# Gating of twelve operations in two slots, the mixed activations' low part on VectorE, and projection waits by pair

## The diff under test

The gating is done in slots 0 and 1: the two largest logits and their places come from `max` and `max_index`, ScalarE takes the exponential of the logit with a bias, and the additions of the first two pairs follow in slot 1, the others up to the fourth one slot earlier or in the same slot each. The subtraction that makes the low part of the mixed activations leaves GpSimd for VectorE, one slot behind its product. TensorE waits for the low part of each pair of chunks just before the matmuls that read it, and no longer for two pairs at once.

```diff
--- before.py
+++ after.py
@@ -20,6 +20,7 @@
 F32 = mybir.dt.float32
 F32R = mybir.dt.float32r
 U8 = mybir.dt.uint8
+U32 = mybir.dt.uint32
 
 P = 128
 NEG_INF = -1.0e9
@@ -41,12 +42,13 @@
 VALUES_AT = {22: 0, 6: 1}
 MIX_AT = {23: (0, 0), 24: (0, 1), 25: (0, 2), 26: (0, 3),
           7: (1, 0), 8: (1, 1), 9: (1, 2), 10: (1, 3)}
+MIX_LO_AT = {k + 1: job for k, job in MIX_AT.items()}
 PROJECT_AT = {27: [(0, 0)], 28: [(0, 1)], 30: [(1, 0), (1, 1)],
               11: [(2, 0)], 12: [(2, 1)], 14: [(3, 0), (3, 1)]}
 Y_AT = {29: 0, 31: 1, 13: 2, 15: 3}
 STATS_SLOT, NORM_SLOT, H_T_SLOT = 1, 3, 5
-GATES_1_SLOT, GATES_2_SLOT, GATES_3_SLOT = 0, 1, 2
-ADD_AT = {0: (), 1: (), 2: (0, 1), 3: (2, 3), 4: (4,), 5: (5,), 6: (6,), 7: (7,)}
+GATES_1_SLOT, GATES_3_SLOT = 0, 1
+ADD_AT = {0: (), 1: (0, 1), 2: (2,), 3: (3,), 4: (4,), 5: (5,), 6: (6,), 7: (7,)}
 
 
 class Seq:
@@ -732,14 +734,15 @@
     p_sum = [sb(f"p_sum{p}", [P, 1]) for p in range(2)]
     p_inv = [sb(f"p_inv{p}", [P, 1]) for p in range(2)]
     logit = sb("logit", [P, E])
-    rank = sb("rank", [P, E])
-    pick1 = sb("pick1", [P, E])
-    picks = sb("picks", [P, E])
-    other = sb("other", [P, E])
-    active = sb("active", [P, E])
-    chosen = picks
-    gate_in, gate_exp = other, rank
-    g1 = sb("g1", [P, 8])
+    weight = sb("weight", [P, E])
+    gate_exp = sb("gate_exp", [P, E])
+    top = sb("top", [P, 8])
+    top_at = sb("top_at", [P, 8], U32)
+    spare = sb("spare", [P, 2])
+    gate_bias = sb("gate_bias", [P, 1])
+    none_open = sb("none_open", [P, 1])
+    gate_sum = sb("gate_sum", [P, 1])
+    gate_inv = sb("gate_inv", [P, 1])
 
     psQ = [ps(f"psQ{k}") for k in range(4)]
     psT = [ps(f"psT{k}") for k in range(2)]
@@ -950,13 +953,6 @@
                         rw = RW[:, i, :].unsqueeze(1).broadcast_to([P, 2, E])
                         inv = p_inv[i % 2][:].unsqueeze(2).broadcast_to([P, 2, E])
                         pool.tensor_tensor(twice, rw, inv, ALU.mult).then_inc(gates_divided, 1)
-                    if attn and k in MIX_AT:
-                        h, u = MIX_AT[k]
-                        pool.wait_ge(mix_hi, 2 * TILES * ab + 4 * h + u + 1)
-                        pair_of = slice(2 * u, 2 * u + 2)
-                        pool.tensor_tensor(mixedT[1][:, pair_of, :], mixed_f[u % 2][:],
-                                           mixedT[0][:, pair_of, :].bitcast(F32), ALU.subtract).then_inc(mix_lo, 1)
-
             bodies(pool, body, [])
 
         @block.scalar
@@ -971,7 +967,7 @@
 
             def gate(t):
                 act.wait_ge(gate_in_ready, t + 1)
-                act.activation(gate_exp[:], gate_in[:], ACT.Exp).then_inc(gate_exp_ready, 1)
+                act.activation(gate_exp[:], logit[:], ACT.Exp, bias=gate_bias[:, 0:1]).then_inc(gate_exp_ready, 1)
 
             copy_h(0, 0)
 
@@ -1036,7 +1032,7 @@
                         h = VALUES_AT[k]
                         act.wait_ge(valued, 2 * ab + h + 1)
                         act.activation(attT[h][:], psM[:, 0:2 * P], ACT.Copy).then_inc(attT_out, 1)
-                    if qkv and g == GATES_2_SLOT:
+                    if qkv and g == GATES_1_SLOT:
                         gate(t)
 
             bodies(act, body, [(moves, MOVES)])
@@ -1071,44 +1067,32 @@
 
             def read_logits(t, p):
                 dve.wait_ge(norm_done, t + 1)
-                link(dve.scalar_tensor_tensor(out=logit[:], in0=psQ[0][:, 0:E], scalar=pow_out[p][:, 1:2],
-                                              in1=neg_sig[:], op0=ALU.mult, op1=ALU.add))
-
-            def gates_1():
-
-                link(dve.tensor_reduce(g1[:, 0:1], logit[:], AX.X, ALU.max))
-                link(dve.scalar_tensor_tensor(out=rank[:], in0=logit[:], scalar=g1[:, 0:1], in1=rev[:],
-                                              op0=ALU.is_equal, op1=ALU.mult))
-                link(dve.tensor_reduce(g1[:, 1:2], rank[:], AX.X, ALU.max))
-                link(dve.tensor_scalar(pick1[:], rev[:], g1[:, 1:2], None, ALU.is_equal))
-                link(dve.scalar_tensor_tensor(out=other[:], in0=pick1[:], scalar=CAUSAL_FILL, in1=logit[:],
-                                              op0=ALU.mult, op1=ALU.add))
-                link(dve.tensor_reduce(g1[:, 2:3], other[:], AX.X, ALU.max))
-
-            def gates_2(t):
-
-                link(dve.scalar_tensor_tensor(out=rank[:], in0=other[:], scalar=g1[:, 2:3], in1=rev[:],
-                                              op0=ALU.is_equal, op1=ALU.mult))
-                link(dve.tensor_reduce(g1[:, 3:4], rank[:], AX.X, ALU.max))
-                dve.tensor_scalar(active[:], logit[:], 0.0, None, ALU.is_gt)
-                dve.tensor_scalar(g1[:, 4:5], g1[:, 0:1], 0.0, None, ALU.is_le)
-
-                dve.tensor_scalar(g1[:, 5:6], g1[:, 0:1], -1.0, 0.0, ALU.mult, ALU.min)
-                link(dve.scalar_tensor_tensor(out=picks[:], in0=rev[:], scalar=g1[:, 3:4], in1=pick1[:],
-                                              op0=ALU.is_equal, op1=ALU.add))
-                dve.tensor_scalar(gate_in[:], logit[:], 0.0, g1[:, 5:6], ALU.max, ALU.add).then_inc(gate_in_ready, 1)
-                link(dve.scalar_tensor_tensor(out=chosen[:], in0=picks[:], scalar=g1[:, 4:5], in1=active[:],
-                                              op0=ALU.mult, op1=ALU.add))
+                dve.scalar_tensor_tensor(out=logit[:], in0=psQ[0][:, 0:E], scalar=pow_out[p][:, 1:2],
+                                         in1=neg_sig[:], op0=ALU.mult, op1=ALU.add)
+                dve.drain()
+
+            def gates_1(t):
+
+                link(dve.max(top[:], logit[:]))
+                dve.tensor_scalar(gate_bias[:], top[:, 0:1], -1.0, 0.0, ALU.mult, ALU.min).then_inc(gate_in_ready, 1)
+                dve.max_index(top_at[:], top[:], logit[:])
+                link(dve.tensor_scalar(none_open[:], top[:, 0:1], 0.0, -1.0, ALU.is_le, ALU.mult))
+
+                link(dve.tensor_scalar(spare[:], top_at[:, 0:2], -float(E), none_open[:, 0:1], ALU.add, ALU.mult))
 
             def gates_3(t, j):
 
                 dve.wait_ge(gate_exp_ready, t + 1)
-                link(dve.tensor_tensor(chosen[:], chosen[:], gate_exp[:], ALU.mult))
-                link(dve.tensor_reduce(g1[:, 6:7], chosen[:], AX.X, ALU.add))
-                link(dve.reciprocal(g1[:, 7:8], g1[:, 6:7]))
+                link(dve.scalar_tensor_tensor(out=weight[:], in0=logit[:], scalar=0.0, in1=gate_exp[:],
+                                              op0=ALU.is_gt, op1=ALU.mult))
+                for n in range(2):
+                    link(dve.scalar_tensor_tensor(out=weight[:], in0=rev[:], scalar=spare[:, n:n + 1], in1=weight[:],
+                                                  op0=ALU.is_equal, op1=ALU.add))
+                link(dve.tensor_reduce(gate_sum[:], weight[:], AX.X, ALU.add))
+                link(dve.reciprocal(gate_inv[:], gate_sum[:]))
                 if not isinstance(t, int) or t >= TILES:
                     dve.wait_ge(gates_divided, t - TILES + 1)
-                dve.tensor_scalar(RW[:, j, :], chosen[:], g1[:, 7:8], None, ALU.mult).then_inc(rw_ready, 1)
+                dve.tensor_scalar(RW[:, j, :], weight[:], gate_inv[:, 0:1], None, ALU.mult).then_inc(rw_ready, 1)
 
             row_stats(0)
             normalise(0, 0)
@@ -1138,9 +1122,7 @@
                     if qkv and g == GATES_1_SLOT:
                         dve.wait_ge(qkv_summed, SLOTS * b + k + 1)
                         read_logits(t, tp)
-                        gates_1()
-                    if qkv and g == GATES_2_SLOT:
-                        gates_2(t)
+                        gates_1(t)
                     if qkv and g == GATES_3_SLOT:
                         gates_3(t, j)
                     for n in ADD_AT[g] if qkv else []:
@@ -1192,6 +1174,13 @@
                         h = GATES_T_AT[k]
                         where = (slice(32, GK), slice(h * 2 * P, (h + 1) * 2 * P))
                         lo(gatesT[where], None, gatesT[where], lambda bank: bank[32:GK, 0:2 * P])
+                    if attn and k in MIX_LO_AT:
+
+                        h, u = MIX_LO_AT[k]
+                        dve.wait_ge(mix_hi, 2 * TILES * ab + 4 * h + u + 1)
+                        pair_of = slice(2 * u, 2 * u + 2)
+                        dve.tensor_tensor(mixedT[1][:, pair_of, :], mixed_f[u % 2][:],
+                                          mixedT[0][:, pair_of, :].bitcast(F32), ALU.subtract).then_inc(mix_lo, 1)
                     if attn and k in MIX_AT:
 
                         h, u = MIX_AT[k]
@@ -1341,12 +1330,13 @@
                         last.then_inc(valued, 1)
                     for i, part in PROJECT_AT.get(k, []) if attn else []:
                         a = TILES * ab + i
-                        pe.wait_ge(mix_lo, 8 * ab + 4 * (i // 2) + 2 * part + 2)
                         bank = y_bank(i, qkv)
                         if part == 0 and bank is psO and not (isinstance(ab, int) and a == 0):
```

(4 more changed lines are left out.)

## What the kernel has to compute

```python
def _gating(hidden_states, sim_matrix, gates):
    logits = _normalize(flat, -1) @ _normalize(sim_matrix, 0) - jax.nn.sigmoid(gates)
    gated = jax.nn.relu(logits)
    mask = _ste(gated)                       # 1 where the logit is above 0
    inactive = jnp.sum(mask, axis=1) == 0
    _, fb_idx = jax.lax.top_k(logits, MIN_EXPERTS)      # 2
    fb = jnp.zeros_like(mask).at[jnp.arange(b * t)[:, None], fb_idx].set(1.0)
    fb_applied = inactive[:, None] & (fb > 0)
    mask = jnp.where(fb_applied, 1.0, mask)
    masked_logits = jnp.where(mask > 0, gated, -jnp.inf)
    return jax.nn.softmax(masked_logits, axis=-1).reshape(b, t, -1)
...
rw = _gating(hidden_states, sim_matrix, gates)
q = jnp.einsum('bte,bted->btd', rw, jnp.einsum('btc,ecd->bted', hidden_states, q_proj))
# k and v likewise
attn = jnp.einsum('bqk,bkd->bqd', jax.nn.softmax(scores, axis=-1), v)   # causal
mixed = attn[:, :, None, :] * rw[..., None]
return jnp.einsum('bted,edc->btc', mixed, o_proj)
```

## The kernel as it stood

| | |
|---|---|
| time, median of 3 runs | 1015.42 us (1013.68 to 1015.49) |
| time of the profiled execution | 1017.61 us |
| its span | 1015.8 us |
| TensorE matmuls busy | 931.0 us (92%) |
| VectorE busy | 652.9 us (64%) |
| ScalarE busy | 230.7 us (23%) |
| GpSimd busy | 252.8 us (25%) |
| TensorE busy in 500 to 600 us | 96.43 us of 100, clock 1.00 |
| TensorE busy in 960 to 1016 us | 43.97 us of 56, clock 0.88 |

### Profiler output for the unedited kernel

One profiled execution on the slowest core, in us unless ns is written; L12 is line 12 of the kernel. 1 busy time (PEld: TensorE's weight loads), 2 busy tenths in 40 slices (PEclk: granted clock), 3 DMA queues, 4 the chain that ended last, 5 costly groups with the idle time before them and its releaser, 6 DMA issues.

```text
span 1015.8 us, 15976 instructions
## 1 busy us (share of the span) xinstructions
PE 931.0 (92%) x5000; PEld 843.6 (83%) x5000; DVE 652.9 (64%) x1875; ACT 230.7 (23%) x543; POOL 252.8 (25%) x408
## 2 busy tenths in 40 slices
PE   4777867999999999999999999999999999999987
PEld 3555545999989998988998899889999989898965
DVE  6788863766565657575666675757574757574742
ACT  6666750211111111111111111112021111111111
POOL 4544444513021302121212121202030212121201
PEclk9788876999999999999999999999999999999998
DMA  5445422110101010101010101010101010101010
GB/s 172 157 168 201 164 94 103 64 52 11 52 12 53 11 53 11 53 11 53 0 62 0 53 10 52 11 53 10 52 11 52 11 52 11 52 12 42 11 42 21
DMA packets 30574, 53.68 MB, mean 53 GB/s; under 512 B 7241, under 2 KB 7241, under 8 KB 30386
## 3 DMA queue, kind: packets, MB, share of 16 engines
q1 hardware_dynamic: 30514, 53.01, 15.2%
HBM read 36.22 MB, written 16.78 MB: 52 GB/s over the span
## 4 chain that ended last, share of the span: by engine, by line
issue 45%; PE 24%; POOL 8%; POOLq 4%; DVE 3%; ACT 0%; DVEq 0%
PE psQ L1265 15%; POOL mixedT_lo L957 7%; PE psO L1351 5%; POOLq L893 1%; POOLq L896 1%; PE psM L1338 1%; POOLq L898 1%; DVE rank L1080 1%; PE psT L1240 1%; POOLq L890 1%; PE psQ L1351 1%; POOL pow_tmp L889 0%; DVE mixed_f L1205 0%; POOL gates_q L952 0%; POOL pow_out L899 0%
## 5 line engine op out<-in xcount | busy, mean ns | idle before, releaser
L1265 PE MATMUL psQ<-Wqkv_hi,hT_hi 128*128 128x384 f32 (+1 forms) x1024 | 353.9, 346 | 8.4 <-DVE acc L1127 7.0
L1265 PE MATMUL psQ<-Wqkv_lo,hT_hi 128*128 128x384 f32 (+1 forms) x1024 | 347.1, 339 | 0.0
L1265 PE MATMUL psQ<-Wqkv_hi,hT_lo 128*128 128x384 f32 (+1 forms) x1024 | 346.8, 339 | 0.0
L1130 DVE SCALAR_TENSOR_TENSOR acc<-psQ,RW,acc 128x192 f32<-128x192 f32 x448 | 162.6, 410 | 229.8 <-PE psQ L1265 229.5
L1265 PEld LDWEIGHTS psQ<-Wqkv_hi,hT_hi 128*128 128x128 f32 x1024 | 193.1, 189 | 14.7 <-DVE acc L1127 11.2
L1265 PEld LDWEIGHTS psQ<-Wqkv_lo,hT_hi 128*128 128x128 f32 x1024 | 193.1, 189 | 1.6
L1265 PEld LDWEIGHTS psQ<-Wqkv_hi,hT_lo 128*128 128x128 f32 x1024 | 192.6, 188 | 0.0
L957 POOL TENSOR_TENSOR mixedT_lo<-mixed_f,mixedT_hi 128x512 fp32r<-128x512 f32 x64 | 82.6, 1302 | 203.6 <-ACT mixedT_hi L1025 203.6
L1351 PE MATMUL psO<-Wo_hi,mixedT_hi 128*128 128x512 f32 x248 | 99.2, 400 | 16.9 <-POOL mixedT_lo L957 16.9
L1351 PE MATMUL psO<-Wo_lo,mixedT_hi 128*128 128x512 f32 x248 | 97.9, 395 | 0.0
L1351 PE MATMUL psO<-Wo_hi,mixedT_lo 128*128 128x512 f32 x248 | 97.5, 393 | 0.0
(11 more groups left out here) (174 smaller groups left out, 1337.5 us busy)
## 6 DMA issues: line engine op xcount, KB each, us to landing
X<-in_x SPq DMA_DIRECT2D x8, 1024.0 KB, 5.5
x_scratch<-XR SPq DMA_DIRECT2D x16, 512.0 KB, 2.8
X<-x_scratch SPq DMA_DIRECT2D x32, 256.0 KB, 2.6
resid<-x_scratch SPq DMA_DIRECT2D x32, 256.0 KB, 3.1
out<-resid SPq DMA_DIRECT2D x32, 256.0 KB, 2.1
stage<-in_w_qkv SPq DMA_DIRECT2D x8, 768.0 KB, 6.2
mixed_f<-in_w_o SPq DMA_DIRECT2D x8, 256.0 KB, 3.1
CTX<-in_ctx_in SPq DMA_DIRECT2D x8, 154.0 KB
```

The lines of the kernel that those rows point to most:

```text
L1130: dve.scalar_tensor_tensor(out=acc[e][:], in0=src, scalar=w, in1=acc[e][:], op0=ALU.mult, op1=ALU.add).then_inc(expert_added, 1)
L1265: last = pe.matmul(psQ[g % 4][:, 0:first_col(g) + PW], x[:, c * P:(c + 1) * P], w[:, c, E + g * PW - first_col(g):E + (g + 1) * PW], start ...
```

## Forecast, written ahead of the run

TensorE was taken as the limit in the second part, with about 24 us of waits nearly all the change could reach; 13 + 5 = 18 us off 1015.4 gave 997.5 us, range 991 to 1006.

## On the chip

Change in run time: -2.3%.

The kernel after takes 991.46 us in the median (990.36 to 993.41), the kernel before 1014.92 us beside it (1013.68 to 1015.49). The ratio is 0.9773, with a 95% interval of 0.9754 to 0.9791: 23.5 us faster. The profiled executions lie further apart, as that of before took longer than each of the runs behind its median and that of after is the fastest of its own: 1017.61 us (span 1015.8) against 990.36 us (span 988.6), 27.2 us in the span. So the traces show some 4 us more of a difference than the medians do.

The account below looks back on a forecast made before the run.

Parts of the forecast that it names:

- The waits for the low part go: TensorE's qkv products in steady state: nearly all of 14.1 us of waits for GpSimd's low part goes, counted as 13 us.
- Three reasons: Low part about 0.7 us on VectorE against 1.3 us, no longer behind the powers; each projection half starts on its first pair.
- The steady state: Second part outside the tail: 13 us of low-part waits and 5 us of accumulator waits go, 18 us together.
- The tail: Last part, 2.8 us of low-part waits: earlier start and slower VectorE chain roughly cancel, no gain counted.
- The slower chain on VectorE: In the tail: product 0.69, high part 0.63, low part 0.69, about 2.1 us a pair against 1.3 us on GpSimd.
- The earlier additions end the accumulator waits: First additions move a slot earlier, so most of TensorE's 7.0 us of accumulator waits goes, say 5 us.
- VectorE does not get fuller: VectorE, 64% busy: low parts add about 5.5 us a batch, gating cuts take off about 8 us.
- The gating was to free 2 us a tile: VectorE gating, nineteen operations to twelve: dropped ones near 0.2 us, `rank` 0.75 us; about 2 us a tile off.
- The strongest way to be slower: VectorE's slot, about 5 us against 2.1 us of products, falls behind; TensorE waits 1 us more per mixing round, 1031 us; slower 0.07.

## Looking back

### Why the prediction was right in direction and cause, and short in its size

The main cause of the 23.5 us is that TensorE, the limiting engine, lost its short waits for the low part of the mixed activations (16.9 us in 16 waits before, none after) and for the accumulators (7.0 us in 5, none after). This was forecast, as 13 us and 5 us, for 997.5 us in all with a range of 991 to 1006; measured were 991.46 us, half a microsecond inside the range. The direction and the cause held; the size was short by about a quarter. Point by point:

- **The waits for the low part go.** Right. Three reasons were given together: VectorE is quicker, the powers are out of its way, and TensorE can start on its first pair. The runs show that there are two ways, and that either is enough. Each wait was only about 1.1 us and fell on the last of four pairs. Letting TensorE wait for each pair by itself, with the low part still on GpSimd, already left 0.7 us of them and took 998.1 us; moving the low part to VectorE alone left 0.9 us and took 999.8 us. Either part brings 15 to 17 us; the two together, with the old gating, took 997.0 us, 18.7 us less than before. They take away the same wait, so their gains do not add.
- **The steady state was counted at 18 us; in the traces it gave 23.1.** The forecast took 13 of 14.1 us and 5 of 7.0 us, discounts for which no row spoke, and all of them went. Two terms were not in it at all. The new gating brought 4.2 us of waits for the attention's softmax. And the same 4,273 matmuls were busy 6.1 us less. The 6.1 us fit the weight loads: their own waits exceeded the matmuls' by 7.0 us before (28.1 us against 21.1) and by 1.1 us after (5.3 against 4.2); that this is the reason was not tested. That the two nearly cancel is luck.
- **The tail was counted at nothing; it gave 3.0 us.** The slower chain on VectorE (product, high part, low part) was to cancel the earlier start. The 2.8 us of waits for the low part went and the waits for `mixed_f` rose from 0.4 to 1.6 us; the other 1.4 us are not accounted for by waits of the matmuls.
- **The earlier additions end the accumulator waits.** Right: they are gone in every kernel with the new gating, and with the old gating put back in the kernel after 6.5 us of them were there again and it took 997.0 us, so the gating is worth 5.5 us there. The step that failed is the tacit one beneath the sum, that this gain stands by itself. The new gating alone made the kernel slower, 1050.8 us, though it has seven operations fewer: it puts gating and two pairs of additions ahead of the row statistics in one slot, GpSimd's powers start later, and the last two low parts stand behind them. TensorE then waited 39.8 us for low parts, and its clock fell behind eight of these waits, for about 14 us. With the powers moved one slot later, and nothing else, the same kernel took 1003.8 us, 12 us less than the kernel before. With the low part on VectorE instead it took 998.6 us, against 999.8 us with the old gating there, a difference within the spread of the runs. So the new gating lost 36 us, gained 12 or 5.5 us, or changed nothing that is clear of noise, by what else was in the kernel; with waits for two pairs, it needs the last low parts to be out of the queue behind the powers, in one way or the other.
- **VectorE does not get fuller.** Right, 619.8 us busy against 652.9, but two of its terms were off and made up for each other. The gating was to free 2 us a tile, 64 us in all; with the subtraction off GpSimd in both it freed 31 us, 1 us a tile (651.1 us busy with the old gating, 619.8 with the new). `rank` at 0.75 us had been read as a costly operation that the new gating drops. It was a cheap one, held by GpSimd's subtraction: with that subtraction off GpSimd and the gating as it was, the same `rank` took 0.235 us instead of 0.699, the shifted logits 0.247 us instead of 0.708, and `H` 0.569 us instead of 0.878. So the 44 us of new work came free by itself, which was not forecast. The Trainium skill, "SBUF — State Buffer", section "Who interferes with whom", says that VectorE and GpSimd share a pair of ports as an exclusive lock, which a VectorE instruction with two SBUF inputs contends for against a GpSimd one that reads SBUF, and `tensor_scalar` in a two-port mode too, and that the later one blocks until the other has finished. The trace agrees for `rank` (two SBUF inputs), which started 0.06 us behind the subtraction and ended 0.04 us after it, while the accumulator operations, with one input in PSUM, kept their 0.41 us beside it. The shifted logits and `H` are `tensor_scalar` and were held too; in which mode they ran, no run shows.
- **The strongest way to be slower**, VectorE's full slot 1 (5.0 us from 584.2 to 589.3 in the kernel after) making the low parts late for TensorE, was real, and in the kernel after the finer waits hide it: the low part of each half's second pair comes out 0.4 to 0.6 us after TensorE has started on the first, and with TensorE waiting for two pairs again the kernel took 998.6 us, 7.1 us more.

Not tried: the new gating and the pair waits together with the low part on GpSimd, and the kernel after with the powers one slot later.

### What to carry to other kernels

Before a wait of the limiting engine is credited to one part of a change, ask how long one such wait is and how many other ways lead past it: here a wait of 1.1 us could be removed by a finer wait at the consumer, two lines of code, or by making the low part on another engine, and the gains did not add. An in-order engine with two jobs is judged by what stands ahead of what; moving work earlier on one engine can delay a third engine's queue, so after any reordering look at which input each queued job waits for first. When an operation is much slower than its like of the same shape, look at what runs beside it before its own cost is counted.

### What the runs showed of the hardware

- A GpSimd subtraction of 128x512 (1.29 us) held some VectorE operations on SBUF data until its own end: 16-column operations of 0.23 us took up to 1.28 us. Taken off GpSimd, its 82.6 us there became 43.9 us on VectorE, and VectorE's busy time did not rise (650.8 against 652.9 us with the old gating).
- TensorE's clock stayed at 1.00 (2.4 GHz) through waits of 1.1 us a round. In the kernel with the gating alone it fell to the lower level of 1.2 GHz during or behind each of the five waits of 3.1 to 3.2 us (404.8 to 847.1 us), behind two of the five of 2.66 us (458.2 and 679.7 us, not 569.9, 791.0 and 900.7) and behind one of 2.26 us (297.8 us), but not behind two of 2.1 us: waits of one length had both outcomes. Each of the eight falls cost about 1.7 us, 14 us of the 700 from 200 to 900 us.
- On 128x16, `max` took 0.178 us and `max_index` 0.081 us for the load of the values and 0.169 us for the search; they replace eight operations of 0.17 to 0.24 us.
